# Second phase: maxima between a tile's two score halves instead of behind them

### Which function is being tuned?

```python
def _L1_xattn_ref(queries, keys, values, valid_lens, Wq, Wk, Wv, Wo):
    ...
    scores = jnp.einsum('bhqd,bhkd->bhqk', q, k) / jnp.sqrt(jnp.float32(hd))
    mask = jnp.arange(skv)[None, None, None, :] < valid_lens[:, None, None, None]
    scores = jnp.where(mask, scores, NEG)
    p_attn = jax.nn.softmax(scores, axis=-1)
    out = jnp.einsum('bhqk,bhkd->bhqd', p_attn, v)
...
x = x + _L0_xattn_ref(_layernorm(x, axis=-1), ctx_1024, ...)
x = x + _L0_ffn_ref(_layernorm(x, axis=-1), ...)
x = x + _L1_xattn_ref(_layernorm(x, axis=-1), ctx_1024, ctx_1024, _lenS2, ...)
x = x + _L1_ffn_ref(_layernorm(x, axis=-1), ...)
```

### Which lines change?

One list of places is another: in the second phase the maxima that had place 3 get place 1. A step with one maximum has it between the halves, a step with two has one between the halves and one behind the values, a step with three has two between the halves and one behind the values. The first phase, the events, the order of the pieces and what each step holds are unchanged.

```diff
 ROOM0, ROOM1 = 48, 21
 TURNS0 = (3, 4, 1, 0, 2, 3, 4, 1)
-TURNS1 = (3, 4, 3, 4)
+TURNS1 = (1, 4, 1, 4)
```

### What does the profiler show before the change?

How to read it: one execution, slowest core, us unless ns; L and a number is a source line. 1 busy time by engine, 2 the same in 40 slices (tenths; PEclk the granted TensorE clock), 3 DMA queues, 4 the chain that set the end, 5 groups by cost and what they waited for, 6 DMA issues and landing times. The chain is left out here.

```text
span 4719.7 us, 70430 instructions
## 1 busy us (share of the span) xinstructions
PE 4300.1 (91%) x26802; PEld 2715.9 (58%) x26802; DVE 2804.7 (59%) x5658; ACT 2467.2 (52%) x4857; POOL 1436.7 (30%) x1342
## 2 busy tenths in 40 slices
PE   5899999999999999999999999999999999989375
PEld 3565656565565656565565656565565656554264
DVE  5256476665657576665657576675657566646255
ACT  1346555554646555554656555454645555465264
POOL 2440324324141424223141423224141423210233
PEclk9899999999999999999999999999999999998798
DMA  3100000000000000000000000000000000000155
GB/s 134 58 9 1 2 8 5 8 5 8 6 8 2 4 8 5 8 6 8 6 8 2 4 8 6 8 6 8 5 8 2 4 8 4 1 4 2 45 195 181
DMA packets 53891, 95.54 MB, mean 20 GB/s; under 512 B 11410, under 2 KB 30642, under 8 KB 52274
## 3 DMA queue, kind: packets, MB, share of 16 engines
q1 hardware_dynamic: 38914, 57.29, 3.7%
q10 hardware_dynamic: 7024, 21.37, 1.2%
q0 software_dynamic: 7616, 12.37, 0.9%
HBM read 35.26 MB, written 31.62 MB: 14 GB/s over the span
## 5 line engine op out<-in xcount | busy, mean ns | idle before, releaser
L975 ACT ACTIVATE probs<-st 123x512 f32<-123x512 f32 (+2 forms) x2688 | 1505.6, 602 | 1108.0 <-PE st L714 659.7
L1240 DVE TENSOR_REDUCE mpart<-rg 128x1 f32<-128x400 f32 (+1 forms) x3072 | 1615.3, 569 | 403.7 <-PE rg L814 220.3
L563 POOL TENSOR_TENSOR prob_sum<-prob_sum,probs 123x1024 f32<-123x1024 f32 (+1 forms) x384 | 931.6, 2426 | 1062.9 <-ACT probs L975 1035.8
L814 PE MATMUL rg<-k,q 128*128 128x400 f32 (+1 forms) x2048 | 737.0, 405 | 102.8 <-POOL q L602 33.6
L814 PEld LDWEIGHTS rg<-k,q 128*128 128x128 f32 x2048 | 382.4, 191 | 378.3 <-DVE mpart L1240 125.1
L718 PE MATMUL st<-q,k 128*123 128x512 f32 (+1 forms) x1664 | 542.9, 407 | 1.4 <-ACT q L1055 1.1
L755 PE MATMUL av<-probs,v 123*9 123x256 f32 (+1 forms) x6656 | 515.9, 381 | 0.0
L750 PE MATMUL av<-probs,v 123*64 123x256 f32 (+1 forms) x3328 | 450.8, 392 | 0.0
L585 POOL TENSOR_TENSOR veps<-mv,eps 128x2 f32<-128x2 f32 x96 | 18.7, 195 | 1327.8 <-DVE mv L1159 1326.4
L709 PE MATMUL st<-q_hi,ctx_hi 128*123 128x512 f32 (+1 forms) x832 | 397.8, 478 | 18.5 <-ACT probs L975 11.7
L812 PE MATMUL rg<-ctx_hi,q_hi 128*128 128x400 f32 (+1 forms) x1024 | 395.5, 415 | 5.8 <-ACT v L1012 3.0
(11 more groups left out here) (277 smaller groups left out, 6340.0 us busy)
## 6 DMA issues: line engine op xcount, KB each, us to landing
w_now<-w SPq DMA_DIRECT2D x46, 512.0 KB, 3.8
sent_rows<-q ACTq DMA_DIRECT2D x10, 1664.0 KB, 23.6
scratch<-in_ctx SPq DMA_DIRECT2D x16, 799.5 KB
h_in<-sent_rows SPq DMA_DIRECT2D x23, 256.0 KB, 3.1
w_raw<-y_rows SPq DMA_DIRECT2D x16, 256.0 KB, 5.4
x_in<-in_x SPq DMA_DIRECT2D x16, 128.0 KB, 5.1
x_keep<-xr SPq DMA_DIRECT2D x16, 128.0 KB, 1.7
w_raw<-in_w ACTq DMA_DIRECT2D x4, 512.0 KB, 7.3
```

Source lines behind the costliest of these rows:

```text
L563: e.tensor_tensor(prob_sum[0:n, g, :], prob_sum[0:n, g, :], probs[0:n, s % 2, :], ALU.add).then_inc(sum_done, 1)
L814: mm(o, q1[:, g, h, qs], k1[:, g, cols], start=True, stop=True).then_inc(ring_ready, 1)
L975: e.activation(probs[0:n, s % 2, half * 512:(half + 1) * 512], st[0:n, k % 3, :], ACT.Exp, scale=SCALE0 if layer == "s0" else SCALE1).then ...
L1240: e.tensor_reduce(held[:, hq, part:part + 1], bank[:, 0:MXW[part]], AX.X, ALU.max).then_inc(ring_dve, 1)
```

### How long did it take before?

| | before |
|---|---|
| median of 3 runs | 4724.13 us (4722.52 to 4724.36) |
| profiled execution, its own time | 4721.43 us |
| its span | 4719.7 us |
| TensorE matmul busy | 4300.1 us, 91% |
| TensorE weight load busy | 2715.9 us, 58% |
| VectorE busy | 2804.7 us, 59% |
| ScalarE busy | 2467.2 us, 52% |
| GpSimd busy | 1436.7 us, 30% |
| mean granted TensorE clock | 0.976 |

### What was expected?

TensorE was taken to bound the second phase. The new order cost 0.00 us a tile, added waits 11 us, filled exponential waits gave back 7 us: net 4 us, 4728 us, between 4702 and 4754 us.

### Faster or slower?

New time over old: 1.0104, so slower.

| | before | after |
|---|---|---|
| median | 4724.24 us (4722.52 to 4727.88) | 4774.7 us (4773.32 to 4777.39) |
| ratio | | 1.0104, 95% interval 1.0091 to 1.0116 |
| span of the profiled execution | 4719.7 us | 4773.0 us |
| TensorE matmul busy | 4300.1 us | 4323.9 us |
| ScalarE busy | 2467.2 us | 2513.0 us |

A forecast was written before the change was run, and what follows sets the result against it.

The forecast's parts named there:

- The order itself: Second-phase TensorE order: half to maximum 0.23, maximum to half 0.18, half to values 0.33 us; 0.74 us as before, net 0.00 a tile.
- the count: Of TensorE's 342 weight-load waits for reductions, 57 were taken to cost 0.2 us each, 11 us slower.
- this very loss: Second half waits along with a maximum whose bank is unread; 0.2 us of scores then come behind the wait, 11 us in all.
- one in six: Estimated share of the 342 weight-load waits for reductions that count, most being hidden under the matmul before: 57 x 0.2 = 11 us.
- in VectorE's hands: A waiting maximum finds its bank still held by VectorE, as the one that idled TensorE for 0.31 us.
- The credit: Second halves wait for exponentials 95 times, 39.5 us; a maximum ahead fills perhaps 0.08 us of each, 7 us gained.
- The strongest case for a faster kernel: VectorE gets moved maxima 0.23 us earlier; exponential waits vanish, reduction waits fall 5 us: 4680 us. Faster by over 0.2%: 0.29.

### Why was the prediction wrong?

- **Main cause.** The moved maxima often find their bank of the three-bank ring not yet read. They stood behind both score halves, and the wait passed, or most of it, while the second half ran; between the halves, TensorE reaches them one half (0.23 us) earlier, the bank comes free when it always did, and the second half has to follow. 248 of the 652 steps with a moved maximum lose more than 0.15 us each, 55.2 us together, against 50.5 us measured for the kernel. Moving the maxima ahead of both halves cost 123 us, and putting only the second of two maxima back behind the halves left 9.3 us. In one step whose second maximum waits for a bank that ScalarE copies, 0.43, 0.67 and 0.90 us pass from the end of the copy to the values with none, one and two halves behind the wait.
- **The order itself was priced rightly.** The prediction held that a step without waits costs the same in either order, 0.74 us from the first half to the values. It does: 0.744 us before, 0.745 us after in the median of the steps with one maximum. The Trainium skill, "PSUM — Partial Sum Buffer", section "Engine vs sequencer instructions", says that matmuls start and complete in program order; the trace after agrees, as in every step the second half starts behind the moved maxima.
- **The step that failed is the count.** The prediction named this very loss, 0.2 us of scores that no longer run during a wait but behind it, and then took only one in six of the 342 waits for reductions as one that counts: 57 x 0.2 = 11 us. Measured: 248 steps at a median of 0.231 us, 55.2 us together. The one in six had no row behind it. Two things were overlooked. A maximum that was just in time before, with no idle TensorE in any row, begins to wait once it is reached 0.23 us earlier, so the waits to count were those that end within 0.23 us of the maximum's turn, hidden ones too. And the line that was counted, TensorE's waits for VectorE's reductions, leaves out all other holders of a bank.
- **VectorE was one of two holders of the banks.** The prediction saw a waiting maximum's bank in VectorE's hands. By which piece had the bank last, 114 of the 248 steps, 26.7 us, needed one with a projected slice of the layer 0 values, which ScalarE copies in 0.587 us; 86 steps, 17.5 us, had banks with maxima alone, read by reductions; 48 steps, 11.0 us, needed banks of other pieces, 44 of them read by VectorE too. By this count the two engines share the loss about evenly, 118 steps for ScalarE and 130 for VectorE, and the copies are the largest single part. With the projection put last in its step in both kernels, so that its bank is needed one maximum later, the two orders stood 35.0 us apart in place of 50.5. With reductions of 200 in place of 400 columns in both they stood 44.6 us apart.
- **The credit was small.** The prediction set 7 us against the loss for second halves that wait for an exponential. Such waits of the scores fell by 4 us, 39.5 to 35.4. The strongest case for a faster kernel, that VectorE gets its maxima earlier and frees banks earlier, did not come: 35.4 of the 39.5 us of waits for exponentials stayed, the waits for reductions rose by 21 us, and VectorE's idle time ahead of its reductions that waits on layer 1 maxima rose from 220.3 to 269.4 us.
- **What stays open.** How much each holder costs is known only roughly. The projection put last took 15 us off the difference by the medians, where 21 were expected from the steps; the shorter reductions took off 6 us where the steps suggested 17, and 30 steps with banks of maxima alone still lose, 29 of them at the same two places of the sequences, where the reduction stands behind other work of VectorE. No run took away both.

### What carries over to other kernels?

On the engine that sets the time, work that waits for nothing is worth most directly ahead of a piece that must wait for its buffer, since it fills the wait. Before moving a piece forward past such work, count every wait that ends within the time it moves, those that show no idle time as well. Find who had the buffer before by walking the ring back as many pieces as it has banks: the holder need not be the engine that reads this kind of piece. A busy sum that grows by the ending of an overlap, 542.9 to 646.9 us here with 407 and 406 ns each, is no cost.

### What was not expected of the hardware?

- A maximum that has waited costs more than its wait. With no wait, the next half starts 0.18 us behind a maximum (2522.09 - 2521.91, before); behind a maximum that waited, 0.29 us (2570.22 - 2569.93, after). There its own weight load starts at 2569.93, just behind the end of the copy it waited for (2569.87), and not beside the matmul ahead of it.
- Half the columns do not halve a reduction: 567 ns for 400 columns and 362 ns for 200, so that by estimate about 157 ns (362 - 205) do not depend on the width. Reductions that follow one another directly start 483 and 283 ns apart, which leaves about 83 ns (283 - 200). The Trainium skill, "Perfetto Trace Analysis", section "Optimizing Scalar/DVE Operations", gives an overhead of about 125 ns of engine-busy time for VectorE on PSUM; the starts measured here put it lower.
